# Normalised 2-D DCT with a residual on one core: stores by single groups, shorter load lead, chain in five steps

**Trace summary.** One profiled execution on the slowest core, in us unless ns is written; L12 is line 12 of the kernel. 1 busy time (PEld: TensorE's weight loads), 2 busy tenths in 40 slices (PEclk: granted clock), 3 DMA queues, 4 the chain that ended last, 5 costly groups with the idle time before them and its releaser, 6 DMA issues.

```text
span 1692.7 us, 51394 instructions
## 1 busy us (share of the span) xinstructions
PE 1668.3 (99%) x20740; PEld 1658.6 (98%) x20740; DVE 1400.2 (83%) x2514; ACT 1248.7 (74%) x2114; POOL 1174.2 (69%) x1029
## 2 busy tenths in 40 slices
PE   6999999999999999999999999999999999999998
PEld 6999999999999999999999999999999999999998
DVE  7988888888888888888888888888888888888874
ACT  4677777777777777777777777777777777777775
POOL 3677777777777777777777776776767777677775
PEclk8999999999999999999999999999999999999999
DMA  9999999999999999999999999999999999999997
GB/s 276 316 328 321 325 320 320 326 326 324 329 308 319 326 325 324 322 328 317 327 321 319 316 326 322 329 324 321 325 322 323 325 324 321 323 328 327 321 318 224
DMA packets 667067, 540.25 MB, mean 319 GB/s; under 512 B 8272, under 2 KB 536784, under 8 KB 666832
## 3 DMA queue, kind: packets, MB, share of 16 engines
q1 hardware_dynamic: 666832, 536.97, 106.3%
HBM read 268.50 MB, written 268.44 MB: 317 GB/s over the span
## 4 chain that ended last, share of the span: by engine, by line
PE 66%; DMA 23%; DVE 6%; SPq 2%; issue 2%; ACT 0%; POOL 0%; DVEq 0%; ACTq 0%; POOLq 0%
PE t_ps L421 38%; DMA x_ring<-x_dram 23%; PE y_ps L435 9%; PE y_ps L438 9%; PE y_ps L437 9%; DVE x_ring L320 3%; DVE part_stats L243 3%; SPq L192 1%; PE chain_ps L446 1%; SPq L184 0%; SPq L218 0%; ACT t_sb L369 0%; ACT th L369 0%; POOL tl L395 0%; DVE sum_of_means L254 0%
## 5 line engine op out<-in xcount | busy, mean ns | idle before, releaser
L395 POOL TENSOR_TENSOR tl<-t_sb,th 128x1024 f16<-128x1024 f32 x512 | 1093.5, 2136 | 508.6 <-ACT t_sb L369 471.6
L421 PE MATMUL t_ps<-dct,x_ring 128*128 128x128 f32 x8192 | 1035.7, 280 | 8.9 <-DMA x_ring<-x_dram 5.8
L369 ACT ACTIVATE th<-t_ps,inverse 128x512 f16<-128x512 f32 x1024 | 704.8, 688 | 403.1 <-PE t_ps L421 368.0
L421 PEld LDWEIGHTS t_ps<-dct,x_ring 128*128 128x128 f32 x8192 | 961.4, 193 | 9.3 <-issue 5.8
L320 DVE SCALAR_TENSOR_TENSOR x_ring<-y_ps,undo,x_ring 128x1024 f32<-128x1024 f32 x513 | 654.8, 1276 | 130.9 <-PE y_ps L438 129.7
L243 DVE BATCH_NORM_STATS2 part_stats<-x_ring 128x6 f32<-128x512 f32 x1024 | 653.8, 681 | 127.2 <-DMA x_ring<-x_dram 127.2
L435 PE MATMUL y_ps<-dh,th 128*128 128x128 f16 x4096 | 712.5, 219 | 1.4 <-POOL tl L395 1.4
L438 PE MATMUL y_ps<-dh,tl 128*128 128x128 f16 x4096 | 712.6, 219 | 0.0
L437 PE MATMUL y_ps<-dl,th 128*128 128x128 f16 x4096 | 712.5, 219 | 0.0
L369 ACT ACTIVATE t_sb<-t_ps,inverse 128x512 f32<-128x512 f32 x1024 | 706.2, 690 | 0.0
L437 PEld LDWEIGHTS y_ps<-dl,th 128*128 128x128 f16 x4096 | 400.8, 98 | 5.9
(11 more groups left out here) (20 smaller groups left out, 136.7 us busy)
## 6 DMA issues: line engine op xcount, KB each, us to landing
out_dram<-x_ring SPq DMA_DIRECT2D x255, 1024.0 KB, 9.4
x_ring<-x_dram SPq DMA_DIRECT2D x254, 0.5 KB, 9.7
x_ring<-x_dram SPq DMA_DIRECT2D x4, 512.0 KB, 6.4
out_dram<-x_ring SPq DMA_DIRECT2D x1, 512.0 KB, 5.7
out_dram<-x_ring SPq DMA_DIRECT2D x2, 256.0 KB, 4.9
dct<-dct_dram SPq DMA_DIRECT2D x1, 64.0 KB, 1.8
```

Of the source, the lines that this page charges most:

```text
L369: last = nc.scalar.activation(into, t, ACT.Identity, scale=inverse[:, b, 1, i:i + 1])
L395: nc.gpsimd.tensor_tensor(tl[:, g % SPLIT_RING, :], t_sb[:, g % T_RING, :], th[:, g % SPLIT_RING, :], ALU.subtract).then_inc(tl_done, 1)
L421: last = nc.tensor.matmul(t_ps[n % T_BANKS][:, i % (BANK // P) * P:(i % (BANK // P) + 1) * P], x_ring[:, s, i * P:(i + 1) * P], dct[:, :], ...
```

**Old kernel.**

| | us |
|---|---|
| median of 3 runs (lowest, highest) | 1695.88 (1692.54, 1696.15) |
| the profiled execution's own time | 1694.53 |
| its span, first to last instruction | 1692.7 |

**Reference program.**

```python
def _gn(v, G=32, eps=1e-5):
    g = v.reshape(B_, G, C_ // G, H_, W_)
    m = jnp.mean(g, axis=(2, 3, 4), keepdims=True)
    s = jnp.var(g, axis=(2, 3, 4), keepdims=True)
    return ((g - m) / jnp.sqrt(s + eps)).reshape(v.shape)
...
y = jnp.einsum('bchw,vw->bchv', x, Wx)
out = jnp.einsum('bchv,kh->bckv', y, Wy)
...
x = x + _L0_conv_ref(_gn(x))
```

**Patch.** Each group is stored by a DMA of its own (512 KB) as soon as its residual is done; loads stay pairs. Sixteen groups are loaded ahead of the first store, in place of 28, and after the stores of each pair up to two pairs follow, until loads stand 22 groups ahead. The regular chain takes five group steps in place of seven, with its TensorE sums placed behind stage 1 instead of ahead of it; statistics are taken 13 groups ahead in place of 15; only the first three batches have the quick chain, in place of four.

```diff
--- before.py
+++ after.py
@@ -36,7 +36,8 @@
 PAIR = 2
 BATCH = 8
 RING = 32
-LOAD_AHEAD = 28
+FIRST_LOADS = 16
+LOAD_AHEAD = 22
 T_RING = 2
 T_BANKS = 3
 SPLIT_RING = 3
@@ -47,17 +48,15 @@
 
 
 FIRST_BATCHES = (BATCH // 2, BATCH // 2)
-FIRST_CHAINS = (-4, 0, 5, 11)
+FIRST_CHAINS = (-4, 0, 5)
 QUICK_PLACES = {(0, 2): [0], (1, 0): [1, 2, 3, 4], (1, 2): [5, 6, 7, 8], (2, 0): [9], (2, 1): [10, 11, 12, 13, 14]}
-CHAIN_PLACES = {(0, 2): [0], (2, 1): [1, 2], (2, 2): [3, 4], (4, 1): [5, 6, 7, 8], (5, 2): [9], (6, 0): [10, 11, 12],
-                (6, 2): [13, 14]}
+CHAIN_PLACES = {(0, 2): [0], (1, 2): [1, 2, 3, 4], (2, 2): [5, 6, 7, 8], (3, 2): [9], (4, 0): [10, 11, 12, 13, 14]}
 FIRST_STATS = {-4: (0, 4), -3: (4, 5), -2: (5, 6), -1: (6, 6), 0: (6, 8), 1: (8, 9), 2: (9, 11), 3: (11, 13), 4: (13, 15),
-               5: (15, 17), 6: (17, 18), 7: (18, 20), 8: (20, 22), 9: (22, 23), 10: (23, 24), 11: (24, 25), 12: (25, 27),
-               13: (27, 28), 14: (28, 30), 15: (30, 31), 16: (31, 32)}
-TOTAL_PLACES = (3, 5)
-ROOT_PLACE = 6
-FIRST_ROOTS = (0, 3, 8, 14)
-CHAIN_AHEAD = 7
+               5: (15, 17), 6: (17, 18), 7: (18, 20), 8: (20, 22), 9: (22, 23), 10: (23, 24)}
+TOTAL_PLACES = (2, 3)
+ROOT_PLACE = 4
+FIRST_ROOTS = (0, 3, 8)
+CHAIN_AHEAD = 5
 STATS_AHEAD = CHAIN_AHEAD + BATCH
 SINGLE_LOADS = 4
 CHAIN = 15
@@ -180,21 +179,13 @@
             def load(g):
                 s = slot(g) // PAIR
                 if inside(g - RING):
-                    sp.wait_ge(stored[s], turn(g) * 16)
+                    sp.wait_ge(stored[s], turn(g) * PAIR * 16)
                 sp.dma_start(
                     x_ring[:, s * PAIR:(s + 1) * PAIR, :].rearrange("p g (i w) -> p (g i) w", w=P),
                     pairs_in[g // PAIR],
                 ).then_inc(loaded[s], 16)
 
-            def store(g):
-                s = slot(g) // PAIR
-                sp.wait_ge(added, g + 1)
-                sp.dma_start(
-                    pairs_out[g // PAIR],
-                    x_ring[:, s * PAIR:(s + 1) * PAIR, :].rearrange("p g (i w) -> p (g i) w", w=P),
-                ).then_inc(stored[s], 16)
-
-            def store_part(g, first, images):
+            def store(g, first=0, images=IMAGES):
                 s, i = slot(g) // PAIR, g % PAIR * IMAGES + first
                 if first + images < IMAGES:
                     sp.wait_ge(last_half, 1)
@@ -205,13 +196,8 @@
                     x_ring[:, slot(g), first * P:(first + images) * P].rearrange("p (i w) -> p i w", w=P),
                 ).then_inc(stored[s], 16)
 
-            def step(g):
-                if g % PAIR == PAIR - 1:
-                    if inside(g) and g != groups - 1:
-                        store(g)
-                    ahead = g + LOAD_AHEAD + 1 - PAIR
-                    if inside(ahead):
-                        load(ahead)
+            def loads_ahead_of_store(q):
+                return min(groups, FIRST_LOADS + 2 * PAIR * q, LOAD_AHEAD + PAIR * q)
 
             def load_one(g):
                 first = g % PAIR * IMAGES
@@ -223,13 +209,18 @@
             sp.dma_start(dct[:, :], dct_t).then_inc(dct_loaded, 16)
             for g in range(SINGLE_LOADS):
                 load_one(g)
-            for g in range(SINGLE_LOADS - LOAD_AHEAD, groups):
-                step(g)
-            store_part(groups - 2, 0, IMAGES)
-            store_part(groups - 1, 0, IMAGES // 2)
-            store_part(groups - 1, IMAGES // 2, IMAGES // 2)
+            for g in range(SINGLE_LOADS, loads_ahead_of_store(0), PAIR):
+                load(g)
+            for q in range(groups // PAIR - 1):
+                store(q * PAIR)
+                store(q * PAIR + 1)
+                for g in range(loads_ahead_of_store(q), loads_ahead_of_store(q + 1), PAIR):
+                    load(g)
+            store(groups - 2)
+            store(groups - 1, 0, IMAGES // 2)
+            store(groups - 1, IMAGES // 2, IMAGES // 2)
             for s in range(RING // PAIR):
-                sp.wait_ge(stored[s], (groups // RING + (2 if s == RING // PAIR - 1 else 0)) * 16)
+                sp.wait_ge(stored[s], (groups // RING * PAIR + (1 if s == RING // PAIR - 1 else 0)) * 16)
 
         @block.vector
         def _(dve):
@@ -453,12 +444,12 @@
                 total(m, 4, total_of_spreads, sum_of_spreads)
 
             def step(g):
+                if inside(g):
+                    stage1(g)
                 for place, add_up in zip(TOTAL_PLACES, (total_means, total_spreads)):
                     m = chain_starting.get(g - place)
                     if m is not None:
                         add_up(m)
-                if inside(g):
-                    stage1(g)
                 if inside(g - STAGE2_LAG):
                     stage2(g - STAGE2_LAG)
 
@@ -479,13 +470,7 @@
             total_means(2)
             stage2(5)
             total_spreads(2)
-            for g in range(8, 13):
-                step(g)
-            stage1(13)
-            total_means(3)
-            stage2(11)
-            total_spreads(3)
-            for g in range(14, groups + RESIDUAL_LAG):
+            for g in range(8, groups + RESIDUAL_LAG):
                 step(g)
```

**Effect.** Slower: a run takes 0.88% more time than it did.

The changed kernel took 1709.78 us (median of 5, 1708.21 to 1715.84) beside 1695.88 us for the kernel before (now the median of 5 as well): ratio 1.0088, 95% interval 1.0067 to 1.0109. It is slower by 14 us. Its profiled execution took 1710.01 us, with a span of 1708.1 us.

A forecast was written before the change was run, and what follows sets the result against it. The prediction took TensorE to bound the steady loop. From 1695.9 us it took off 1.0 for a start loss that goes and added 1.5 for a load stall: 1696.4 us, no measurable change, range 1691 to 1704.

The forecast's parts named there:

- TensorE sets the pace, so nothing can be gained there; the change only has to keep feeding it: Steady loop, 600 to 1000 us: TensorE busy for all 400.00 us, VectorE with 64 us to spare, ScalarE 100; no gain.
- The change touches no matrix multiplication: Steady loop: with no matrix multiplication changed, TensorE gains nothing; VectorE's slack should take the five-step chain.
- The loss at 65 to 75 us goes, 1.0 us: Start: TensorE's 1.01 us loss, where the fourth quick chain and extra statistics crowd VectorE, vanishes; 1.0 us taken off.
- The loss at 40 to 45 us: Start: TensorE's loss of 2.49 us stays, because its chain and statistics are unchanged.
- Loads come later; a stall of 0 to 3 us at group 16: Start: load of groups 16 and 17 goes out near 34 us, not 25.9; VectorE stalls 0 to 3 us before the chain.
- the 1.5 us of the sum: Start: time added for VectorE's stall of 0 to 3 us while waiting for the later load of groups 16 and 17.
- Splitting a store moves the same bytes: Stores: splitting them leaves the bytes moved unchanged; no time added for it.
- The prediction's way to the other side: Steady loop: smaller stores with six groups less lead cost 1% of the 322 GB/s DMA rate, 1710 us; slower, chance 0.30.

**Why the prediction was wrong.**

The prediction said 1696.4 us, no change that can be measured, with a range of 1691 to 1704; the time was 1709.78 us, 0.88% slower.

**The main cause.** The bound is the queue of transfers, and the shorter lead and the single stores together leave it no margin. A lead of 22 groups in place of 28 takes away the reserve of loaded groups: the load of group 100 landed 5.1 us before its statistics in the kernel before, and just when it was needed in the changed one. With single stores the queue at this lead is slower than TensorE, and without a reserve it sets the pace of every group: in the changed kernel the loads of groups 60 to 490 went out every 3.293 us and TensorE began these groups every 3.293 us, where 3.235 us was its pace in the kernel before while data were in time. In us of the whole run: the load of group 30 went out 12.3 us later, the next 470 groups of loads took 1548.1 us in place of 1534.5, and 9.9 us came back behind the last load. VectorE's wait for loads between 100 and 900 us rose from 7.1 to 119.6 us; the wait alone is not the loss, as with the shorter lead alone it was 101.8 us and TensorE kept its pace. With 28 groups of lead put back into the changed kernel it ran at 0.993 of the kernel before, with stores of pairs put back at 0.9976, and as changed at 1.0088 in the first measurement and 1.0041 in a second one. Each of the two alone in the kernel before came to 1.0022 (lead) and 0.9987 (single stores). So neither gives the loss by itself.

**"TensorE sets the pace, so nothing can be gained there; the change only has to keep feeding it": this step failed.** It was read from TensorE's 400.00 us busy in a window of 400. But from 100 us on SyncE, which issues the transfers, never paused for more than 0.6 us in the kernel before as well, its stores went out 12 us or more behind the results that they store, and loads moved at 3.265 us a group (1534.5 / 470), slower than TensorE's 3.235 a group while data were in time (stage 1 of group 100 began at 344.9 us and that of group 250 at 830.2). TensorE looked like the bound because it lived on a reserve. Between 900 and 1560 us the kernel before, too, waited for loads, by 102.8 us on VectorE. So the sum had no term for the pace of the queue, and that is where the time went. The Trainium skill, on the page "Trainium Kernel Development and Optimization", section "Performance Expectations", calls matmul busy time a bad metric for how close a kernel is to its roofline, because matmuls are pipelined. The traces agree: between 200 and 600 us TensorE was busy for 400.00 us both with 5014 matmuls (the old chain, pairs, a lead of 22) and with 5036 (the new chain, single stores, a lead of 28).

**"The change touches no matrix multiplication": failed too.** The sums over partitions, two small multiplications on TensorE for each batch, moved behind stage 1. The new chain alone (the steps that turn statistics into scales, spread over five group steps in place of seven, with the sums moved and the statistics taken later) gave 6.0 us: 1684.18 beside 1690.17 us. Which of these makes the gain was not separated. The change contained a gain that its other two parts hid.

**"The loss at 65 to 75 us goes, 1.0 us": right.** TensorE was busy for 5.00 us in both five-microsecond windows after, and 4.75 and 4.24 before. The reason given, the fourth quick chain and the extra statistics, fits every run: all kernels with the new chain lost nothing there, and the two that kept the old one (single stores alone, shorter lead alone) lost 1.02 us each. The loss at 40 to 45 us stayed, 2.16 us in place of 2.49, with 0.33 us more in the window before it.

**"Loads come later; a stall of 0 to 3 us at group 16": failed in its kind.** The load of groups 16 and 17 was forecast near 34 us and went out at 33.1 us. It landed at 40.05 us, 0.7 us before its statistics began, so there was no wait at all; with stores of pairs put back it landed at 43.57 us and VectorE waited 2.7 us. But the delay was taken as a single event at the start. It was a debt: by group 30 loads were 12.3 us late, from six more groups stored ahead of each load, and in the changed kernel nothing of it was made up, for at group 500 they were 25.9 us late. A faster queue makes part of it up: with stores of pairs and the shorter lead alone the load of group 30 went out 10.2 us later than with single stores alone on the same chip, and the last load 4.8 us later. So the 1.5 us of the sum stood for a debt of 12.3 us and a queue that lost another 13.6 us.

**"Splitting a store moves the same bytes": right in bytes, wrong in price.** The sum gave the splitting nothing. The transfers by themselves took 1631.12 us with single stores and 1619.62 us with pairs at the same lead, 0.71%. The prediction's way to the other side, 1% of the DMA rate and 1710 us, named the mechanism, and was given too little weight: 0.30 for slower against 0.47 for no change. That it met 1709.78 us is in part luck: loads did take 0.9% longer, but the 12.3 us of delay at the start and the 9.9 us regained at the end, which it did not count, nearly cancel, and in the second measurement the change cost 0.41%.

**What stays open.** Beside the working engines, single stores with 28 groups of lead showed no slower queue: the loads of groups 30 to 500 took 1527.8 us (old chain) and 1529.6 us (new chain), and 1529.4 us with pairs and the new chain. With 22 groups of lead pairs took 1521.6 and 1523.3 us, less than with 28, and single stores did not gain: 1548.1 us in the first measurement of the change, 1530.7 us in the second, there in its fastest execution. Why pairs run faster at the short lead and single stores do not was not settled. Nor is it known why the change cost 0.88% in one measurement and 0.41% in the other; the kernel before took 1695.88 us beside the first and 1690.17 us beside the second, so a chip that moves data more slowly may have made part of the first. Whether the loss needs the new chain as well was not run: single stores with the short lead were measured with the five-step chain only. Shown is that single stores cost 0.71% at a lead of 22 even with the engines idle, and that with the new chain the loss needs both the short lead and the single stores.

**What to carry to other kernels.**

Before calling an engine the bound, see whether the transfers have a margin: look at how far stores lag their results, how long before its use a load lands, and whether the wait for loads grows along the run. A deep prefetch hid a queue that was 0.9% too slow here for 900 us. Cutting the lead and splitting the stores were each cheap while the other left room, and dear together. When several changes are made at once, measure each: here the new chain alone was worth 0.39%, with single stores and the old lead 0.7%, and the shorter lead gave it all away.

**What the runs showed of the hardware that was not expected.**

- Loads with no store beside them moved less than loads and stores mixed: with no engine at work and single stores with 28 groups of lead, 290 GB/s between 10 and 45 us, ahead of the first store, and 331 GB/s between 100 and 600 us.
- The longer lead made the transfers by themselves slower: 1638.97 us with 28 groups and 1631.12 us with 22, both with single stores. Of these 7.9 us, 5.7 us lie between the loads of groups 30 and 500 (1489.0 and 1483.3 us), away from both ends; the cause is not known.
- With single stores and 22 groups of lead the queue moved 332 GB/s when no engine worked (100 to 600 us), and 321 and 325 GB/s beside the working engines in the two measurements of the changed kernel (200 to 600 us), the second of them in its fastest execution and on another chip than the transfers alone.
- SyncE's time in a DMA issue did not go by the bytes: a load of 1 MiB held it 1.4 us beside single stores and 3.2 us beside pairs (medians).
